# Routed outputs scattered by token, two more expert-0 tiles in front, and all mixes at the end

### Which function is being tuned?

```python
route_prob = softmax(xt @ Ws + bs)
p, routes = max(route_prob), argmax(route_prob)
h = gelu(einsum('td,edf->tef', xt, W1) + b1)
out = einsum('tef,efd->ted', h, W2) + b2
common = out[:, 0]
sel = out[token, routes]
final = where(routes == 0, common, p * sel + (1 - p) * common)
```

### Which lines change?

The 16 gathers at the end go. Each routed tile's result is now scattered by GpSimd, one indirect DMA per routed tile, straight to its token's row in `routed_outputs`. For that every token row carries its token number, which is read back by 23 small DMAs of 8 bytes per row, and GpSimd forms the row numbers with two small operations per tile. Rows of `routed_outputs` are zeroed early. The common tiles are split 13 in front and 3 behind, instead of 11 and 5. After the last scatter, eight contiguous DMAs of 192 KB read the results by image; all 16 mixes, the 32 transposes, eight ScalarE copies (one per image, before one per tile) and eight output DMAs follow in a row at the end.

```diff
-    FIRST = DRAIN + 6
+    FIRST = DRAIN + 8
-    YB, GB, FB = 4, NT, 4
+    YB, GB, FB, OB = 4, NT, NF, 4
...
         def gpsimd_part(pool):
-            for i in range(YB):
-                pool.wait_ge(y_stored[i], 16 * len(range(i, NR, YB)))
-            pool.wait_ge(rows_ready, 1)
-            for t in range(NT):
-                if t >= GB:
-                    pool.wait_ge(mixed, t - GB + 1)
-                pool.indirect_dma_start(out=sel[:, t % GB, :], out_offset=None, in_=ys,
-                                        in_offset=bass.IndirectOffsetOnAxis(ap=row[:, t:t + 1], axis=0)
-                                        ).then_inc(gathered[t % GB], 16)
+            pool.wait_ge(front["rows_zeroed"], 16)
+            for j in range(NR):
+                pool.wait_ge(id_loaded[j % YB], 16 * (j // YB + 1))
+                pool.tensor_tensor(home_f[:, 1:2], tid[:, j % YB, 1:2], jint[:, j:j + 1], ALU.mult
+                                   ).then_inc(home_sums, 1)
+                pool.wait_ge(home_sums, j + 1)
+                pool.tensor_tensor(home[:, j:j + 1], tid[:, j % YB, 0:1], home_f[:, 1:2], ALU.add).then_inc(home_kept, 1)
+                pool.wait_ge(home_kept, j + 1)
+                pool.wait_ge(y_kept, routed_at(j) + 1)
+                pool.indirect_dma_start(out=ys, out_offset=bass.IndirectOffsetOnAxis(ap=home[:, j:j + 1].bitcast(U32), axis=0),
+                                        in_=yo[:, j % YB, :], in_offset=None
+                                        ).then_inc(y_stored[j % YB], 16)
...
             def load(j):
                 if j >= YB:
                     sp.wait_ge(h_mm[1], routed_at(j - YB) + 1)
+                    sp.wait_ge(home_kept, j - YB + 1)
                 r = sp.value_load(rtile[0:1, j:j + 1], min_val=0, max_val=LAST_ROW)
                 sp.dma_start(tokT[:, j % YB, :, :], xs[bass.ds(r, T), :], transpose=True
                              ).then_inc(tok_loaded[j % YB], 16)
+                sp.dma_start(tid[:, j % YB, :].bitcast(F16), xs[bass.ds(r, T), ID:ID + 4]).then_inc(id_loaded[j % YB], 16)
...
-                for j in range(NR):
-                    if j + YB < NR:
-                        load(j + YB)
-                    sp.wait_ge(y_kept, routed_at(j) + 1)
-                    sp.dma_start(ys[j * T:(j + 1) * T, :], yo[:, j % YB, :]).then_inc(y_stored[j % YB], 16)
+                for j in range(YB, NR):
+                    load(j)
+                for i in range(YB):
+                    sp.wait_ge(y_stored[i], 16 * len(range(i, NR, YB)))
                 for b in range(B):
-                    sp.wait_ge(fin_kept, TPI * (b + 1))
-                    sp.dma_start(out[b].rearrange("(k c) i j -> c k (i j)", k=2), outc[:, b % 2, :, :]
-                                 ).then_inc(out_stored[b % 2], 16)
+                    sp.dma_start(sel[:, TPI * b:TPI * (b + 1), :],
+                                 ys[b * TPI * T:(b + 1) * TPI * T, :].rearrange("(t p) c -> p t c", p=T)
+                                 ).then_inc(selected[b], 16)
+                for b in range(B):
+                    sp.wait_ge(fin_kept, b + 1)
+                    sp.dma_start(out[b].rearrange("(k c) i j -> c k (i j)", k=2), outc[:, b % OB, :, :]
+                                 ).then_inc(out_stored[b % OB], 16)
...
# VectorE, tile(n)
+                if n == N:
+                    for t in range(NT - 1):
+                        mix(t)
                 if n >= 1:
                     keep_y(n - 1)
+                if n == N:
+                    mix(NT - 1)
-                if n == DRAIN + 2:
-                    gather_rows()
-                for t in mixes(n):
-                    mix(t)
...
# TensorE, tile(n)
                 if DRAIN < n <= N:
                     outputs(n - 1)
-                for t in results:
-                    result_to_channels(t)
+                if n == N:
+                    for t in range(NT):
+                        result_to_channels(t)
...
# SyncE, in the weight loads of expert 1
+                if e == 1:
+                    sp.wait_ge(route_consts, 3)
+                    sp.dma_start(ys[0:NT * T, :].rearrange("(t p) c -> p t c", p=T),
+                                 void[:, 0:2 * C].bitcast(F32).unsqueeze(1).to_broadcast([128, NT, C])
+                                 ).then_inc(rows_zeroed, 16)
```

More of the change, by code:

```diff
@@ L47 @@
 KB = LC + 2
+ID = ONE + 2
 DRAIN = 5
@@ L81, in build @@
     xs = nc.dram_tensor("sorted_tokens", (NE * REG, XW), F16, kind="Internal").ap()
-    ys = nc.dram_tensor("sorted_outputs", (NR * T, C), F32, kind="Internal").ap()
+    ys = nc.dram_tensor("routed_outputs", ((NT + NR) * T, C), F32, kind="Internal").ap()
     b1_rows = nc.dram_tensor("b1_rows", (2, NE, FF), F16, kind="Internal").ap()
@@ L119, in build @@
         slot = sbw("slot", [128, NT], U32)
-        row = sbw("row", [128, NT], U32)
+        home = sbw("home", [128, NR], I32)
+        tid = sbw("tid", [128, 4, 2], I32)
+        home_f = sbw("home_f", [128, 2], I32)
+        jint = sbw("jint", [128, NR], I32)
         etile = sbw("etile", [1, NR], I32)
@@ L185, in attention @@
         g[n] for n in ("ohc", "oh", "cand", "r16", "eio9", "base16", "slot", "void", "ys"))
-    b2s, pid, w1stage, w2stage = (g[n] for n in ("b2s", "pid", "w1stage", "w2stage"))
+    b2s, pid, w1stage, w2stage, jint = (g[n] for n in ("b2s", "pid", "w1stage", "w2stage", "jint"))
     x, Wo_b, rpb, rel, Ws, bs, W1, b1, W2, b2 = (
@@ L351, in attention @@
         scattered = sem("scattered")
+        rows_zeroed = sem("rows_zeroed")
         PE_PROGRAM = (("x_to_tokens", 0), ("project_values", 1), ("weights_to_keys_1", 4),
@@ L525, in gpsimd_part @@
                       allow_small_or_imprecise_dtypes=True).then_inc(consts0, 1)
+            pool.iota(jint[:, :], [[1, NR]], base=0, channel_multiplier=0).then_inc(consts0, 1)
             pool.iota(pid[:, :], [[0, 1]], base=0, channel_multiplier=1,
@@ L528, in gpsimd_part @@
             pool.memset(ltm[:, :, 0:1], 0.0).then_inc(consts0, 1)
-            pool.wait_ge(consts0, 18)
+            pool.wait_ge(consts0, 19)
             pool.memset(ones16[:, :], 1.0).then_inc(consts, 1)
@@ L783, in tails @@
                 dve.memset(xhl[:, :, ONE:ONE + 2], 1.0).then_inc(tails_ready, 1)
+                dve.wait_ge(consts, 1)
+                dve.wait_ge(tails_ready, 2)
+                ids = xhl[:, :, ID:ID + 2].bitcast(I32).rearrange("p t c -> p (t c)")
+                dve.tensor_scalar(ids, kio[:, :], minus_row[:, 0:1], None, ALU.subtract).then_inc(tails_ready, 1)
             def table_low():
@@ L806, in small_weights @@
                 dve.wait_ge(route_consts, 3)
+                void_id = void[:, ID:ID + 4].bitcast(I32)
+                dve.tensor_scalar(void_id[:, 0:1], minus_row[:, 0:1], -1.0, float(NT * T), ALU.mult, ALU.add
+                                  ).then_inc(route_consts, 1)
+                dve.tensor_scalar(void_id[:, 1:2], minus_row[:, 0:1], 0.0, float(T), ALU.mult, ALU.add
+                                  ).then_inc(route_consts, 1)
                 dve.tensor_scalar(base16[0:1, :], eio[0:1, :], float(REG), None, ALU.mult).then_inc(route_consts, 1)
@@ L949, in choose @@
                 dve.wait_ge(lg_kept, GROUP * (group + 1))
-                dve.wait_ge(route_consts, 4)
+                dve.wait_ge(route_consts, 6)
                 link(dve.tensor_reduce(top, lg[:, ts, :], AX, ALU.max))
@@ L1191, in xh_to_channels @@
                 if t == 0:
-                    pe.wait_ge(tails_ready, 2)
+                    pe.wait_ge(tails_ready, 3)
                 bank = p_n[:, 0:2 * T].bitcast(F16).rearrange("p (b n) -> p b n", b=4)
@@ L1257, in attention @@
                     s_biased=s_biased, pT_kept=pT_kept, o_norm=o_norm, q_kept=q_kept, kbd_ready=kbd_ready,
-                    oh_ready=oh_ready, slots_ready=slots_ready, scattered=scattered)
+                    oh_ready=oh_ready, slots_ready=slots_ready, scattered=scattered, rows_zeroed=rows_zeroed,
+                    route_consts=route_consts)
 def experts(nc, g, front):
@@ L1269, in experts @@
     oh, cand, r16, rtile, rpad, void = (g[n] for n in ("oh", "cand", "r16", "rtile", "rpad", "void"))
-    b2s, pid, w1stage, w2stage, row = (g[n] for n in ("b2s", "pid", "w1stage", "w2stage", "row"))
+    b2s, pid, w1stage, w2stage, home, tid, home_f, jint = (
+        g[n] for n in ("b2s", "pid", "w1stage", "w2stage", "home", "tid", "home_f", "jint"))
     HF = NF // 2
-    YB, GB, FB = 4, NT, 4
-    FIRST = DRAIN + 6
+    YB, GB, FB, OB = 4, NT, NF, 4
+    FIRST = DRAIN + 8
     TILES = ([("common", t) for t in range(FIRST)] + [("routed", j) for j in range(NR)]
@@ L1277, in experts @@
     N = len(TILES)
-    MIX_STEP = FIRST + NR + 2
     def common_at(t):
@@ L1288, in next_routed @@
         return TILES[n + 1][1] if n + 1 < N and TILES[n + 1][0] == "routed" else None
[L1290 to L1295, removed]
     with ExitStack() as ctx:
@@ L1317, in experts @@
```

(76 more changed lines are left out.)

### Where does the old version spend its time?

The page is one execution under the profiler, slowest core; times in us unless marked ns, Lnnn a source line. Parts: engine busy times, 40 slices in busy tenths (PEclk is TensorE's granted clock), DMA queues, the critical chain, the costliest instruction groups (busy, mean ns, idle before and its releaser), DMA issues.

```text
span 335.2 us, 9701 instructions
## 1 busy us (share of the span) xinstructions
PE 287.6 (86%) x3586; PEld 247.5 (74%) x3586; DVE 247.8 (74%) x541; ACT 189.9 (57%) x418; POOL 149.4 (45%) x208
## 2 busy tenths in 40 slices
PE   4986989899997988897898798899999999985293
PEld 4754767677676766675798798799999999972091
DVE  2748899999998899988554498799898898431152
ACT  2435677777776668695665295355464545520143
POOL 3257678888877798989444400000000000067400
PEclk9998699999998999997899989799999999995578
DMA  4504453333324233333201321212222231122224
GB/s 126 168 23 75 122 155 113 102 104 101 119 86 118 65 99 95 101 114 103 76 19 63 128 80 45 50 51 75 72 70 73 70 79 46 37 59 73 59 70 118
DMA packets 38528, 28.48 MB, mean 85 GB/s; under 512 B 17303, under 2 KB 37658, under 8 KB 38483
## 3 DMA queue, kind: packets, MB, share of 16 engines
q1 hardware_dynamic: 36451, 23.89, 25.6%
q0 software_dynamic: 1536, 3.67, 3.4%
q10 hardware_dynamic: 496, 0.31, 0.4%
HBM read 16.62 MB, written 7.33 MB: 71 GB/s over the span
## 4 chain that ended last, share of the span: by engine, by line
PE 56%; DVE 16%; issue 8%; ACT 7%; another core or an unknown queue 6%; POOL 3%; DMA 1%; DVEq 0%; ACTq 0%; POOLq 0%
PE p_s L1615 9%; PE p_qk L1644 8%; PE p_t L1615 8%; PE p_qk L1102 6%; PE p_v L1644 6%; PE p_v L1115 4%; DVE sc L875 4%; PE p_x L1184 3%; DVE kc L854 2%; PE p_t L1142 2%; PE p_n L1176 2%; DVE hp L1529 2%; PE p_s L1061 1%; ACT hf L1407 1%
## 5 line engine op out<-in xcount | busy, mean ns | idle before, releaser
L1529 DVE TENSOR_TENSOR hp<-hf,hp 128x384 f16<-128x384 f32 x78 | 42.8, 556 | 40.6 <-ACT hf L1407 34.5
L1358 POOL DMA_INDIRECT w1d<-sorted_outputs,row x16 | 15.5, 972 | 107.9 <-DMA sorted_outputs<-yo 103.3
L1404 ACT ACTIVATE hp<-p_t 128x384 f16<-128x384 f32 x38 | 18.7, 492 | 48.8 <-PE p_t L1615 27.7
L1404 ACT ACTIVATE hp<-p_s 128x384 f16<-128x384 f32 x40 | 19.8, 495 | 28.5 <-PE p_s L1615 28.4
L1102 PE MATMUL p_qk<-xnT,wT 96*128 96x128 f32 x192 | 27.2, 296 | 0.0
L1102 PEld LDWEIGHTS p_qk<-xnT,wT 96*128 96x128 f32 x192 | 25.1, 208 | 0.5 <-issue 0.2
L545 POOL TENSOR_SCALAR rstd<-mv 128x1 f32<-128x1 f32 x32 | 8.2, 257 | 38.2 <-DVE mv L844 28.1
L1644 PE MATMUL p_qk<-w2s,hp 128*128 128x192 f16 x162 | 19.2, 270 | 6.4 <-issue 6.0
L1615 PE MATMUL p_t<-tokT,w1d 128*128 128x128 f16 (+1 forms) x360 | 22.6, 220 | 2.5 <-DVE w1d L1516 2.5
L1615 PEld LDWEIGHTS p_t<-tokT,w1d 128*128 128x128 f16 (+1 forms) x360 | 21.3, 98 | 2.6 <-issue 2.6
L1516 DVE COPY w1d<-w1s 128x3072 f16 x23 | 21.9, 953 | 1.3 <-issue 1.3
(11 more groups left out here) (216 smaller groups left out, 771.9 us busy)
## 6 DMA issues: line engine op xcount, KB each, us to landing
w2stage<-in_L_ffn_W_dram SPq DMA_DIRECT2D x18, 288.0 KB, 3.0
w1stage<-in_L_ffn_W_dram SPq DMA_DIRECT2D x18, 192.0 KB
w1stage<-in_L_ffn_W_dram SPq DMA_DIRECT2D x36, 96.0 KB
sorted_outputs<-yo SPq DMA_DIRECT2D x23, 96.0 KB, 1.6
xin<-in_x_dram SPq DMA_DIRECT2D x8, 192.0 KB, 3.4
out_dram<-outc SPq DMA_DIRECT2D x8, 192.0 KB, 2.1
sorted_tokens<-void SPq DMA_DIRECT2D x9, 128.0 KB
w1s<-w1s SPq DMA_DIRECT2D x9, 96.0 KB
```

Source lines behind the costliest of these rows:

```text
L1358: pool.indirect_dma_start(out=sel[:, t % GB, :], out_offset=None, in_=ys, in_offset=bass.IndirectOffsetOnAxis(ap=row[:, t:t + 1], axis=0)) ...
L1404: act.activation(hp[:, n % 2, 0, HF * h:HF * h + HF, :], p_h[n % 2][h][:, 0:HF * T].rearrange("p (f t) -> p f t", f=HF), ACT.Gelu, scale=1 ...
L1529: dve.tensor_tensor(hp[:, n % 2, 1, HF * h:HF * h + HF, :], hf[:, n % 2, h, :].rearrange("p (f t) -> p f t", f=HF), hp[:, n % 2, 0, HF * h ...
```

### How long did it take before?

| what | value |
|---|---|
| median of 3 runs | 338.08 us |
| profiled execution, its time | 336.98 us |
| its span in the profile | 335.2 us |
| PE busy | 287.6 us (86%) |
| DVE busy | 247.8 us (74%) |
| 16 gathers on POOL (L1358) | 15.5 us, 972 ns each, first at 294.3, last at 313.5 us |
| 16 earlier scatters on POOL (L586) | 17.1 us, 1068 ns each |
| output DMA, 192 KB | 2.1 us from issue to landing (median) |
| input image DMA, 192 KB | 3.4 us from issue to landing (median) |

### Faster or slower?

Change in run time: -7.3%.

The kernel takes 312.47 us after the change (median of 10 runs, 311.61 to 314.91) against 337.83 us before (10 runs, 335.13 to 339.83): a ratio of 0.927, 95% interval 0.923 to 0.930. The profiled execution has a span of 311.6 us against 335.2.

The account below looks back on a forecast made before the run. TensorE bounds the routed stage, something else the end. Last result kept at 294.8, scatter 3, load 3.4, mixing near 301, pipeline about 6, output DMA 2.1: span 312, time about 314; predicted 315 us, range 309 to 323.

Parts of the forecast that it names:

- The crawl costs 17.7 us and the change removes it.: End, tiles 35 to 38: every engine crawls while the 16 gathers are issued; 17.7 us lost, which the change removes.
- Scatters, one per tile, do not bring it back.: Routed stage: scatters spread one per 3.27 us tile, so the 17.7 us lost during the gathers goes away.
- Two more common tiles in front hide the start of the routed tiles; I count 3.5 of 4.1 us.: Start of routed stage: two more common tiles hide 2.45 us idle and 1.6 us slow tiles; 3.5 us counted.
- The end runs from the last scatter over the loads to the output.: End: last result kept at 294.8, scatter 3 us, load 3.4, mixing near 301, pipeline about 6, output DMA 2.1.
- The added work runs on engines that have room.: Elsewhere: 23 scatters of about 1.1 us, 23 small id loads and early zeroing run on engines with room.
- The strongest way to the other side: Routed stage: each scatter starves other engines' instruction streams, about 1.1 us per tile, 25 us, time 340; chance of slower 0.05.

### Why was the prediction right?

The main cause of the gain: 16 gathers, issued on GpSimd one after the other, brought the other engines nearly to a standstill (the crawl) for about 18 us, and the change has no such run any more. In the kernel before, the three tiles 35 to 38 took 27.5 us; in the kernel after they take 9.8 us, which is 17.7 of the 23.6 us. It was shown both ways. With the gathers alone replaced by plain loads the kernel before took 318.33 us instead of 337.83; with 16 spare gathers in a row added at another place, which nobody waits for, the changed kernel took 330.7 us instead of 312.47. Eight spare gathers in a row gave 320.93 us.

The steps one by one:

- "The crawl costs 17.7 us and the change removes it." Right, in mechanism and size: 17.7 us between the same tiles.
- "Scatters, one per tile, do not bring it back." Right for the changed kernel: the 22 tiles from 13 to 35 take 71.9 us in both kernels, with no scatter before and one per tile after. It is the run that does the harm and not the kind of DMA: four earlier scatters in a row make TensorE wait for "issue" 0.39 to 0.47 us at a time, while sixteen spare gathers, one right behind each of sixteen scatters with a pause after the pair, leave no such wait. A fill of 2 us behind each of eight spare gathers also took the crawl away, but that kernel measured 317.64 us, 5.2 us more than the changed kernel, of which its trace puts 3.8 us where the fills hold up VectorE; so these two kernels show the spacing by their waits, not by their times.
- "Two more common tiles in front hide the start of the routed tiles; I count 3.5 of 4.1 us." The 4.1 us were 2.45 of idle time and 1.6 of a slower pace of two tiles. The size came out, 4.2 us at tile 13 between the two traces, but the reason is right only in part. With eleven tiles in front again the changed kernel took 314.29 us, 1.8 us more and within the uncertainty, and in its trace the start lost 1.6 us, not 4.1. So in the changed kernel the two tiles are worth 1.6 us at the start. The other 2.5 us come from a thing that the prediction did not have: the change also drops four VectorE operations (0.96 us) that made the row numbers of the gathers, ahead of the weight copy that TensorE waits for; and with the idle time at 1.49 us instead of 2.45 the granted clock stayed at 1.00 where it had fallen to 0.50, which is the 1.6 us of the slow pace. (In the kernel before with plain loads for the gathers these operations stayed: 2.46 us idle, and the clock fell to 0.50 as well.) This is read from the traces; no run drops these operations alone, and none moves the two tiles alone, which may have hidden all 4.1 us. That the term came out is luck in part.
- "The end runs from the last scatter over the loads to the output." Right: the last result was forecast as kept at 294.8 and is at 294.2; the scatter was to need 3 us and takes 3.5 from there to its landing at 297.6; the mixes were to start near 301 and start at 300.7; tile 38 was to end at 302.8 and ends at 301.9; the pipeline to the last output DMA was to take 6 us and takes 6.7; an output DMA was to take 2.1 us and takes 2.9. Span forecast 312, found 311.6, with errors of under 1 us to both sides that partly cancel. The sum gave a time of 314; the step from there to the 315 of the forecast has no term.
- "The added work runs on engines that have room." Mis-sized. I took 1.1 us for a scatter; in the routed stage one takes 1.51 us in the mean, and with its two small operations GpSimd is busy for 2.1 us of each 3.27. One more indirect DMA per tile made GpSimd the limit and cost 11.8 us. The change fits, with about 1 us of GpSimd's time left per tile.

The strongest way to the other side, that each scatter starves the instruction streams of the other engines and each tile loses 1.1 us, did not come: tiles stayed at 3.27 us. That instruction streams are what the run of gathers starves is likely, but not shown (see the last part).

### What carries over to other kernels?

Read a stretch in which several engines stand still at once with "issue" (a wait that ends on nothing the profile shows) or "remote" as the releaser as a sign of something outside the data flow, and look at what GpSimd and the DMA queues do there. Issue indirect DMAs one at a time between other work instead of in a run: 23 scatters, one per 3.27 us tile, cost TensorE nothing here, while four scatters in a row already made it wait. Keep count of GpSimd's time per tile when you do, since a second indirect DMA per tile already made it the limit.

### What did the runs show of the hardware?

**Instructions and gathers.** What stops in the crawl looks like the supply of instructions. In the kernel before, two stretches of 19 us: the first, 275 to 294 us, is undisturbed, the second, 298 to 317 us, is the crawl (DMA queue, kind: packets, MB, share of 16 engines).

```profile
q1 hardware_dynamic: 1682, 0.78, 14.5%
q8 instruction: 3, 0.05, 1.0%
q14 instruction: 1, 0.01, 0.1%
```

```profile
q0 software_dynamic: 673, 1.38, 26.0%
q8 instruction: 1, 0.02, 0.3%
```

One instruction packet instead of four, and none in 198 to 216 us where the 16 spare gathers ran, while the DMA engines are only 26% busy. Engines that stand still also need fewer instructions, so this may be effect as well as cause; no run separates the two. With scatters and spare gathers in pairs, and a pause behind each pair, five instruction packets came in 20 us (240 to 260) beside a nearly equal load from GpSimd's queue, 23.0%. The Trainium skill, page "Runtime: NRT & Kernel Launch", section "Instruction fetch mechanics", says that each sequencer fetches its next block of instructions by a DMA queue of its own while the present one executes, and that the cost of going from one block to the next is mostly hidden. The trace agrees that instructions come by DMA queues (q8 and q14 above); whether the crawl is such a fetch that comes late is not shown.

**GpSimd and VectorE.** In the changed kernel with eight spare gathers and a fill of about 2 us behind each, a VectorE operation of 0.18 us took 1.69 us beside a fill on GpSimd and ended with it, and a weight copy took 2.45 us instead of 0.95. Not every VectorE operation is held up: a reduction of 0.34 us, at 196.37 beside the first fill, took no longer. The other way round, a scatter of the changed kernel takes 1.63 us when it starts while VectorE copies weights and 0.98 us after the copies have ended:

```profile
285.13 1.63 POOL L1378 DMA_INDIRECT routed_outputs<-yo,home  x1 [0.90 <-DVE yo L1558]
288.41 0.98 POOL L1378 DMA_INDIRECT routed_outputs<-yo,home  x1 [0.90 <-DVE yo L1558]
```

The Trainium skill, page "SBUF — State Buffer", section "SBUF: two separate sides", says that VectorE and GpSimd share one pair of ports, and that of a GpSimd operation and a VectorE operation in a mode that uses two ports the one that starts first holds the pair for its whole instruction, while the other waits. The trace agrees with it in both directions, by the numbers just given.
